# Graph network kernel: message and self networks two rounds behind the row norm, and 784 steps with four buffers and row numbers in SBUF

## What was changed

Steps run in passes 2 to 8 only, eight per group of seven chunks instead of seven (two chunks carry two steps each). They have four buffers for their loads and sums instead of two. The row numbers of a step, which ScalarE's queue read from DRAM tables, are copied once into a row of SBUF and read from there. In the message and self stages the networks take the rows of round r - 2 instead of r - 1; the centred message rows get buffers of their own (`x_edge`), so the gather target `x_in` is free after the centring; the square root's reciprocal and the scaling move to the next round on VectorE. Messages are added one round later.

```diff
-LEAD_M, LEAD_N = 8, 9
+LEAD_M, LEAD_N = 10, 9
-ADD_LAG = 7
+ADD_LAG = 8
-STEPS = 8 * CHUNKS * GROUPS
+GROUP_STEPS = 8
+STEPS = 7 * GROUP_STEPS * GROUPS
+STEP_SLOTS = 4
+CHUNK_STEPS = ((0,), (1,), (2,), (3, 4), (5,), (6, 7), ())
...
+                    sp.wait_ge(look_done, T)
+                    sp.dma_start(step_rows[0:1, :], step_at[0:STEPS, :].rearrange("(o k) h -> o (k h)", o=1)).then_inc(steps_loaded, 16)
...
             def load_step(k, h):
-                edge, node = step_at_edge(k), step_at_node(k)
+                edge = act.value_load(step_rows[0:1, ds(k * STEP_SLOTS, 1)], min_val=0, max_val=LAST_TILE * P)
+                node = act.value_load(step_rows[0:1, ds(k * STEP_SLOTS + 1, 1)], min_val=0, max_val=LAST_TILE * P)
                 act.wait_ge(step_mm, k + 1)
                 act.dma_start(step_x[h], xp[ds(node, P), :]).then_inc(step_loaded[h], 16)
...
             def store_step(k, h):
-                edge = step_at_edge(k)
+                edge = act.value_load(step_rows[0:1, ds(k * STEP_SLOTS, 1)], min_val=0, max_val=LAST_TILE * P)
                 act.wait_ge(step_added, k + 3)
-                act.wait_ge(step_stored, 16 * (k + 2))
+                act.wait_ge(step_stored, 16 * (k + STEP_SLOTS))
...
+            with act.Fori(1, STEPS // STEP_SLOTS) as i:
+                for h in range(STEP_SLOTS):
+                    load_step(STEP_SLOTS * i + h, h)
+                    store_step(STEP_SLOTS * i + h - STEP_SLOTS, h)
...
# GpSimd, message rounds
-                        pool.wait_ge(t_done, MSG[0] + NS * (r - 1))
+                        pool.wait_ge(ln_step, LN * (r - 2) + 3)
...
# VectorE, message rounds
-                m, o = r - 1, 1 - b
+                m, o = r - 2, 1 - b
+                if live(r - 1, ROUNDS):
+                    row_rs(r)
+                hidden_var(MSG, m - 2, b)
+                if live(r - 1, ROUNDS):
+                    row_scale(r, x_edge[o][:, :, 0:D])
...
+                    row_centre(r + 1, x_in[b], x_edge[b][:, :, 0:D])
...
                 if live(r, ROUNDS):
                     row_vars(r + 1)
-                for t in range(1, Q):
-                    msg_scan(y, b, t)
-                if live(r, ROUNDS):
-                    row_scale(r + 1, x_in[b][:, :, 0:D])
...
# TensorE, message rounds
-                m, o = r - 1, 1 - b
+                m, o = r - 2, 1 - b
-                transposes(m, x_in[o])
-                src_columns(m - 3, b)
+                transposes(m, x_edge[b])
+                src_columns(m - 3, o)
```

More of the change, by code:

```diff
@@ L78, in build_program @@
     step_edges, step_nodes = dram("step_edges", [STEP_COLS * P]), dram("step_nodes", [STEP_COLS * P])
-    step_at = [dram(f"step_at{h}", [1, STEP_COLS * P], i32) for h in range(2)]
+    step_at = dram("step_at", [STEP_COLS * P, STEP_SLOTS], i32)
     in_rows = dram("in_rows", [NP], i32)
@@ L134, in build_program @@
         step_x = [first_rows[:, 2 * P + h * D:2 * P + (h + 1) * D] for h in range(2)]
-        step_dst = [sb(f"step_dst{h}", [P, P]) for h in range(2)]
-        step_sum = [sb(f"step_sum{h}", [P, D]) for h in range(2)]
+        step_dst = [sb(f"step_dst{h}", [P, P])[:, :] for h in range(2)]
+        step_sum = [sb(f"step_sum{h}", [P, D]) for h in range(STEP_SLOTS)]
         step_i, step_j, step_k = (sb(n, [P, STEP_COLS]) for n in ("step_i", "step_j", "step_k"))
-        step_ij = [sb(f"step_ij{h}", [P, STEP_COLS], i32) for h in range(2)]
+        step_ij = sb("step_ij", [P, STEP_COLS, STEP_SLOTS], i32)
         first_of_t = sb("first_of_t", [P, T], i32)
@@ L161, in build_program @@
         assert 2 * LOOK * P + 8 * T <= 4 * U * D
+        step_rows = late[:, 0:STEPS * STEP_SLOTS].bitcast(i32)
+        at = STEPS * STEP_SLOTS
+        step_dst += [late[:, at + h * P:at + (h + 1) * P] for h in range(2)]
+        step_x += [late[:, at + 2 * P + h * D:at + 2 * P + (h + 1) * D] for h in range(2)]
+        assert at + 2 * P + 2 * D <= 2 * U * D
         src_slot = [sb(f"src_slot{b}", [P, U]) for b in range(2)]
@@ L212, in carve @@
             return a
-        x_in = [carve(NS * Q, D + DE) for _ in range(2)]
+        x_in = [carve(NS * Q, D) for _ in range(2)]
+        x_edge = [carve(NS * Q, D + DE) for _ in range(2)]
         m_run, m_xs, m_tot = ([carve(Q, D) for _ in range(2)] for _ in range(3))
+        messages = [carve(NS * Q, D) for _ in range(2)]
+        for_messages = used[0]
+        used[0] = 0
+        e_sum, e_self, e_x1, e_sq, e_out = ([carve(NS * Q, D) for _ in range(2)] for _ in range(5))
+        used[0] = max(used[0], for_messages)
         y_sq = carve(NS * Q, D)
@@ L223, in build_program @@
         msq, v1, v1c, sd1, rs1, mn, v2, sd2, rs2 = (carve(NS * Q) for _ in range(9))
-        messages = [carve(NS * Q, D) for _ in range(2)]
         msum = [carve(Q, D) for _ in range(2)]
@@ L229, in build_program @@
         e_got = [carve(NS * Q, 2 * D) for _ in range(2)]
-        e_agg, e_sum, e_self, e_x1, e_x, e_y, e_sq, e_out = ([carve(NS * Q, D) for _ in range(2)] for _ in range(8))
+        e_agg, e_x, e_y = ([carve(NS * Q, D) for _ in range(2)] for _ in range(3))
         f_mn, f_v2, f_sd_t, f_rs_t = (carve(NS * Q) for _ in range(4))
@@ L269, in build_program @@
          scaled, ln_step, ln_act, f_row, f_norm, e_step, zeroed, x_copied,
-         steps_made, steps_kept, steps_loaded, hot_ready, step_mm, step_added, step_stored) = [sem(n) for n in names]
-        (idx_loaded, x1_stored, m_idx, m_rows, m_ea, m_val_loaded, m_got, tot_stored, step_loaded, adds_done, e_added, src_stored,
+         steps_kept, steps_loaded, hot_ready, step_mm, step_added, step_stored) = [sem(n) for n in names]
+        (idx_loaded, x1_stored, m_idx, m_rows, m_ea, m_val_loaded, m_got, tot_stored, adds_done, e_added, src_stored,
          m_add_loaded, msum_stored, self_stored, sums_kept, e_idx_loaded, e_loaded, e_x1_loaded, e_gathered, out_stored,
-         tail_stored, self_loaded) = [
+         self_loaded) = [
             [sem(f"{n}{b}") for b in range(2)] for n in
-            ("idx_loaded x1_stored m_idx m_rows m_ea m_val_loaded m_got tot_stored step_loaded adds_done e_added src_stored "
+            ("idx_loaded x1_stored m_idx m_rows m_ea m_val_loaded m_got tot_stored adds_done e_added src_stored "
              "m_add_loaded msum_stored self_stored sums_kept e_idx_loaded e_loaded e_x1_loaded e_gathered out_stored "
-             "tail_stored self_loaded").split()]
+             "self_loaded").split()]
+        step_loaded = [sem(f"step_loaded{h}") for h in range(STEP_SLOTS)]
         gathered = [[sem(f"gathered{b}{c}") for c in range(CHUNKS)] for b in range(2)]
@@ L351, in wait_old @@
                 eng.wait_ge(signal, value)
-        M_TAIL, S_TAIL, N_TAIL = ADD_LAG, 5, 4
+        M_TAIL, S_TAIL, N_TAIL = ADD_LAG, 6, 4
         def block(r):
@@ L459, in one_step @@
                 if isinstance(s, int) and s == 1:
-                    sp.wait_ge(steps_made, 4)
+                    sp.wait_ge(weights_step, 4)
                     for table, t in ((step_edges, step_i), (step_nodes, step_j)):
                         sp.dma_start(table.rearrange("(c p) -> p c", p=P), t[:, :]).then_inc(steps_kept, 16)
-                    for h in range(2):
-                        sp.dma_start(step_at[h][0, :].rearrange("(c p) -> p c", p=P), step_ij[h][:, :]).then_inc(steps_kept, 16)
-                    sp.wait_ge(steps_kept, 16 * 5)
+                    sp.dma_start(step_at.rearrange("(c p) h -> p c h", p=P), step_ij[:, :, :]).then_inc(steps_kept, 16)
+                    sp.wait_ge(steps_kept, 16 * 4)
                     sp.dma_start(step_edge[:, :], step_edges[0:STEPS].partition_broadcast(P)).then_inc(steps_loaded, 16)
@@ L494, in _ @@
                 sp.wait_ge(src_stored[b], 16 * PAIRS)
-            sp.wait_ge(step_stored, 16 * (STEPS + 2))
+            sp.wait_ge(step_stored, 16 * (STEPS + STEP_SLOTS))
             sp.wait_ge(scanned, T * K_STEPS)
@@ L499, in msg_round @@
             def msg_round(r, b):
-                at = {y: block(r - y) for y in (0, 2, 4, 6, ADD_LAG - 1) if later(r, y)}
+                o = 1 - b
+                at = {y: block(r - y) for y in (0, 1, 2, 4, 7) if later(r, y)}
                 if live(r, ROUNDS):
@@ L505, in msg_round @@
                     if later(r, 2):
-                        sp.wait_ge(ln_step, LN * (r - 2) + 1)
+                        sp.wait_ge(ln_step, LN * (r - 2) + 3)
                     sp.dma_start(m_run[b], run_g[LAST][:, at[0], :]).then_inc(m_rows[b], 16)
                     sp.dma_start(m_xs[b], srcx_g[:, at[0], :]).then_inc(m_rows[b], 16)
-                    if later(r, 2):
-                        sp.wait_ge(t_done, MSG[0] + NS * (r - 1))
-                    sp.dma_start(x_in[b][:, Q:2 * Q, 0:D], dstx_g[:, at[0], :]).then_inc(m_rows[b], 16)
+                    sp.dma_start(x_in[b][:, Q:2 * Q, :], dstx_g[:, at[0], :]).then_inc(m_rows[b], 16)
+                y = r - 1
+                if live(y, ROUNDS):
+                    if later(y, 2):
```

(207 more changed lines are left out.)

29 lines of the change are left out of this document (10 added, 19 removed).

## The computation

```python
def step(h, _):                       # ten times, 50,000 nodes and edges, 64 features
    msgs = h[edge_src] * edge_weight[:, None]
    agg = segment_sum(msgs, edge_dst, N_NODES)
    return 0.9 * agg + 0.1 * x, None

def mlp(x, layers):                   # two layers, 128 and 64 wide
    for W, b, g, beta in layers:
        x = layernorm(relu(x @ W + b), g, beta)
    return x

x1 = layernorm(x + h)
messages = mlp(concat([x1[s], e]), msg_layers)     # s: senders, then receivers
aggr = segment_sum(messages, r, N_NODES)           # r: receivers, then senders
h_nodes = mlp(x1, self_layers)
out = layernorm(x1 + mlp(h_nodes + eps * h_nodes + aggr, node_layers))
```

## Baseline

| what | us |
|---|---|
| profiled execution, its time | 11,006.18 |
| its span | 11,004.6 |
| busy: PE / DVE / ACT / POOL | 3,326.0 / 4,818.0 / 1,280.0 / 5,268.9 |
| end of pass 0, of pass 9 (GpSimd's L683, first and last start) | 556.6, 7,945.2 |
| end of the message stage (GpSimd's L750) | 9,589.3 |
| gather of the passes, L673: mean of one | 0.955 |
| message gather, L731: mean of one, four per round | 1.020 |
| add to `aggr_src`, L741: mean of one, four per round | 1.654 |
| gap between two of GpSimd's DMAs in a row | 0.30 |

### Its profile

The page is one execution under the profiler, slowest core; times in us unless marked ns, Lnnn a source line. Parts: engine busy times, 40 slices in busy tenths (PEclk is TensorE's granted clock), DMA queues, the critical chain, the costliest instruction groups (busy, mean ns, idle before and its releaser), DMA issues. The chain is left out here.

```text
span 11004.6 us, 114230 instructions
## 1 busy us (share of the span) xinstructions
PE 3326.0 (30%) x12596; PEld 2426.9 (22%) x12596; DVE 4818.0 (44%) x14882; ACT 1280.0 (12%) x3140; POOL 5268.9 (48%) x5181
## 2 busy tenths in 40 slices
PE   6531000000000000000000000111187777666588
PEld 1100000000000000000000000111166666554476
DVE  8754222222222222222222222333367777555588
ACT  0000000000000000000000000011133333333344
POOL 7777543542543543543443444433256666644300
PEclk6555555555555555555555555555555555555555
DMA  5632221221221222222222222211134444333354
GB/s 158 182 69 54 52 47 42 51 48 41 52 46 42 50 46 45 48 48 44 48 48 45 48 46 47 43 39 39 41 63 63 65 65 65 57 95 95 100 137 123
DMA packets 1278635, 697.90 MB, mean 63 GB/s; under 512 B 887833, under 2 KB 1140473, under 8 KB 1277811
## 3 DMA queue, kind: packets, MB, share of 16 engines
q0 software_dynamic: 215680, 193.40, 12.6%
q1 hardware_dynamic: 615101, 340.10, 11.0%
q10 hardware_dynamic: 447478, 161.13, 6.2%
HBM read 409.08 MB, written 304.09 MB: 65 GB/s over the span
## 5 line engine op out<-in xcount | busy, mean ns | idle before, releaser
L673 POOL DMA_INDIRECT got<-run_sums,idx x3528 | 3368.3, 955 | 3250.6 <-DVE sums L1166 2176.0
L1661 PE MATMUL ps<-first_row_t 128*128 128x64 f32 x1568 | 540.4, 448 | 6089.5 <-DVE first_row_t L1146 6079.1
L1153 DVE SCALAR_TENSOR_TENSOR step_sum<-step_sum,step_keep,ps 128x64 f32<-128x64 f32 x784 | 219.7, 280 | 4040.8 <-DMA dst_x<-step_sum 4039.0
L1661 PEld LDWEIGHTS ps<-first_row_t 128*128 128x128 f32 x1568 | 393.2, 312 | 6239.5 <-DVE first_row_t L1146 6228.7
L1166 DVE SCALAR_TENSOR_TENSOR sums<-sums,same,got 128x64 f32<-128x64 f32 x3528 | 1005.8, 285 | 401.8 <-issue 29.3
L871 ACT ACTIVATE late<-sums,end 128x64 f32<-128x64 f32 x392 | 104.2, 336 | 7751.3 <-DVE sums L1166 7751.3
L741 POOL DMA_INDIRECT aggr_src<-xw,m_add x392 | 648.2, 1654 | 132.9 <-issue 98.7
L1743 PEld LDWEIGHTS ps<-mean_h,xw 128*128 128x128 f32 x3136 | 625.0, 304 | 147.5 <-issue 147.5
L1743 PE MATMUL ps<-mean_h,xw 128*128 128x1 f32 x3136 | 632.8, 332 | 0.0
L731 POOL DMA_INDIRECT xw<-run_sums,m_src x392 | 399.9, 1020 | 457.8 <-PE ps L1709 314.2
L761 POOL DMA_INDIRECT xw<-totals,e_idx x392 | 389.2, 993 | 409.5 <-DMA e_idx<-first_of 285.9
(11 more groups left out here) (243 smaller groups left out, 7058.6 us busy)
## 6 DMA issues: line engine op xcount, KB each, us to landing
run_sums<-sums SPq DMA_DIRECT2D x882, 128.0 KB, 1.8
got<-run_sums,idx POOLq DMA_INDIRECT x3528, 2.7
step_dst<-dst_vals ACTq DMA_DIRECT2D x784, 64.0 KB, 2.9
aggr_src<-zeros ACTq DMA_DIRECT2D x28, 896.0 KB
first_row_t<-xp ACTq DMA_DIRECT2D x784, 32.0 KB, 1.8
dst_x<-step_sum ACTq DMA_DIRECT2D x784, 32.0 KB
totals<-xw SPq DMA_DIRECT2D x196, 128.0 KB, 2.2
src_x<-got SPq DMA_DIRECT2D x14, 896.0 KB, 6.0
```

Of the source, the lines that this page charges most:

```text
L673: pool.indirect_dma_start(got[b][:, t, :], None, table, OFF(ap=idx[b][:, t:t + 1], axis=0)).then_inc(gathered[b][t // CH], 16)
L1661: M(ps_step[h], step_hot[h], step_x[h], start=True, stop=True).then_inc(step_mm, 1)
```

## On the chip

The kernel now needs 28.1% less time.

The changed kernel takes 7,918.25 us (7,911.48 to 7,929.32, four runs) against 11,009.72 us of the kernel before, measured with it: the ratio is 0.7192, 95% interval 0.718 to 0.7205. The profiled execution has a span of 7,927.5 us.

What follows compares the result with a forecast made beforehand. The prediction took the per-step chain on ScalarE's queue to bound passes 2 to 9. Sum: 11,007 - 2,745 (passes) + 40 (collisions) - 200 (message stage) = 8,100 us, range 7,970 to 8,400.

Steps and rivals of the forecast that it cites:

- The chain of steps on ScalarE's queue, and not the gathers, bounded passes 2 to 9: Passes 2 to 9: a step costs ScalarE's queue 8.6 us, while a chunk's four gathers need only 5.
- With reads from SBUF a step would fit in the 4.4 us: ScalarE's queue: a step would cost well under the 4.4 us that eight steps per 35 us group leave.
- four slots would cover the landings: Steps' loads and stores: four slots cover their landing, so passes 2 to 8 run at the gathers' rate.
- Passes 2 to 9 would last as long as pass 1: Passes 2 to 9: eight passes at 516 us, 4,128 us instead of 6,873, 2,745 us less.
- 40 us in all for collisions: Passes: 40 us given back for stores and loads colliding with gathers.
- The message stage would lose TensorE's wait for the scaled rows: Message stage: TensorE's wait for VectorE's scaling, 213 us over 55 rounds of 16.4 us, goes with two rounds of distance.
- settle at 14.3 us per round: Message stage: 14.3 us per round taken, GpSimd needing 13.1 and TensorE some 15.5; 200 us less over 98 rounds.
- The self stage would stay: Self stage: it waits for its gathers, so its time does not change.

## Review

### Why the prediction was right in its main mechanism and too high in its time

The main cause of the 3,091 us is that three row numbers per step are read from SBUF instead of DRAM: passes 2 to 9 became 2,811 us shorter, and the message stage, with its networks two rounds behind, gave 264 us more. With only these reads put back to DRAM, and everything else of the change kept, the kernel took 11,094.67 us, as much as the kernel before (ratio 1.0004); with the reads in SBUF and only two step buffers it took 7,922.74 us. The reads moved to SBUF with nothing else changed were not run, so that eight steps per group and a last pass without steps add nothing of their own is not shown. By an estimate from the traces they need not: seven steps of 3.7 us take 26 us of the 35 us that a group's gathers take.

- **The chain of steps on ScalarE's queue, and not the gathers, bounded passes 2 to 9.** Right. A step took 8.6 us of the queue, and takes 3.7 us now; a read went from 2.38 to 0.70 us. The profile of before named the landing of the step's store as what VectorE waited for, 4,039 us in all. That was the last link of the chain and not its cost: with four buffers and DRAM reads VectorE waited about as long at the step's loads, 3,465 us in the passes.
- **With reads from SBUF a step would fit in the 4.4 us that eight steps per group leave it, and four slots would cover the landings.** Right, with 0.7 us to spare, though the price of such a read was a guess: no run had shown it. Four slots do cover the landings, but two do as well: passes 1 to 9 took 4,568.5 us with two, and 4,581.0 us with four on the same chip.
- **Passes 2 to 9 would last as long as pass 1, 516 us, plus 40 us in all for collisions.** This step failed by size: 4,168 us were forecast, 4,061.9 us measured, 106 us less. Pass 1 is not a clean sample. Its first gather starts 12.3 us after the carry in the trace of the kernel after (569.44 - 557.15), because this first carry lands late and another row is fetched ahead; in pass 3 it starts 4.2 us after (1582.94 - 1578.71). Without those 8.1 us a pass at the gathers' rate takes about 508 us, and the eight took 506 to 509 us. Eight times 8.1 us are 65 us of the miss. The other 40 us are the collisions, of which nothing shows in the passes' length: the mean gather was 962 ns in pass 1 and 959 ns in passes 2 to 9 (954 ns before), although the DMA engines were busy for 37% of the time in passes 2 to 9, not 22%.
- **The message stage would lose TensorE's wait for the scaled rows and settle at 14.3 us per round, 200 us less.** The wait went; this step too failed by size: the stage lost 263.6 us. The 14.3 us were taken between GpSimd's need, 13.1 us, and 15.5 us for TensorE at its lower clock (1.2 GHz). No run shows these 15.5 us. TensorE was busy for 12.5 us per round before (684.79 us in 55 rounds, mean granted clock 0.58 of full speed) and for 10.8 us after (712.99 us in 66 rounds, 0.68). It did not limit, and the round came down to GpSimd's own pace, 13.6 us. That pace is 0.5 us above the 13.1 us, because a message gather took 1.143 us instead of 1.020; why it did is not shown. With the networks one round behind again the kernel took 8,196.42 us, and buffers of their own for the centred rows, which let GpSimd gather before the transposes, gave none of that back (8,201.13 us). So GpSimd's wait for the transposes alone did not set the round before. In that last run TensorE still waited 211.5 us in 900 for VectorE's scaled rows, and VectorE up to 2.4 us in every round at one place, in half of the rounds named as a wait for TensorE; that these two waits form the loop which set the round is argued and not shown, as the second round of distance came together with a new order of work within a round.
- **The self stage would stay.** Right: self and node stages together changed by 3 us. GpSimd there still waits for its index loads, 256.7 us against 285.9 us before.

These terms add up to the miss: 106 + 64 + 3 = 173 of the 182 us between 8,100 and 7,918 us; the rest lies between the profiled execution (7,927.5 us) and the median. The range allowed 130 us downwards, less than the 170 us by which the passes and the message stage were off together.

### What to carry to other kernels

In this kernel a queue that read its addresses from DRAM paid 2.38 us for each read, one after the other, and the views of the profile used here showed this only as gaps between DMA issues on that queue and as other engines waiting for landings; measure the gap between issues before adding buffers. Four buffers did not help while the queue's own time was 8.57 us per step, and were not needed once it was 3.7 us. When a stage is taken as the sample for another's floor, subtract what happens only once in it.

### What was not expected of the hardware

- A register read from SBUF on ScalarE's queue still takes 0.70 to 0.77 us, so three of them are 2.2 of the 3.7 us of a step.
- The first carry of the kernel lands 10.2 us after its issue, the median one 3.2 us.
- The kernel before took 11,009.72 us when it was measured with the kernel after and 11,090.66 us on the chip of the experiments, 0.7% more. It was not profiled there, so where those 80 us lie stays open.
- The mean granted TensorE clock in the message stage was 0.58 before, with a wait of up to 5.4 us ahead of the transposes in each round, and 0.68 after, with one of up to 4.3 us at another place in every second round, though TensorE's busy time in 900 us grew only from 685 to 713 us. It stayed at 0.58 with the networks one round behind and buffers of their own for the centred rows.
